# Linear attention: the neighbouring pairs' matmuls in half-size pieces, one to a unit

## The diff under test

The extra work of a pair is put into functions of its own, for the first pair (order as before), for the pairs 1 to 6 (`even_fill`) and for the last pair (`closing_fill`, in which some steps lie a unit later or earlier). In pairs 1 to 6 TensorE's qkv matmuls, output matmuls and the matching VectorE steps are split into halves, one a unit. ScalarE's steps are renumbered to match: the second turned z is copied in unit 11 where it was 12, context in 7 where it was 8, x2 in 12, logits' copies in 13 and 14, where they were 13, 14 and 15. The core of it:

```diff
 # TensorE
-            def make_qk(j, p):
-                for t in two:
+            def make_qk(j, p, parts=two):
+                for t in parts:
...
+            def even_fill(j, q, u, place, finish, after):
+                if u < 4:
+                    if place and u == 3:
+                        pe.wait_ge(s["slots_ready"], j - 1)
+                    make_qk(j + 1, u // 2, (u % 2,))
+                if place and u == 2:
+                    pe.wait_ge(s["qk_ready"], (j + 1) * 4 + 2)
+                    ranks(j - 2)
+                if u in (4, 5):
+                    make_v(j + 1, (u - 4,))
+                if finish and u == 6:
+                    pe.wait_ge(s["v_ready"], turn(j + 1, 1))
+                    turn_context(j - 1, 1 - q)
+                if finish and u in (7, 8):
+                    project(j - 1, (u - 7,))
+                if u == 10:
+                    if finish:
+                        pe.wait_ge(s["o_added"], j)
+                    turn_z(j + 1, 0)
+                if u == 11:
+                    turn_z(j + 1, 1)
+                if finish and u == 12:
+                    pe.wait_ge(s["zT_ready"], (j + 1) * 4 + 4)
+                    turn_x2(j - 1)
+                if finish and u == 13:
+                    router(j - 1)
+                if after and u == 15:
+                    if finish:
+                        pe.wait_ge(s["logits_ready"], j)
+                    turn_x(j + 2)
...
             def pair(j, q, place, finish, prepare, after):
...
-                    if finish and u + early == 15:
+                    if finish and u == 14:
                         turn_logits(j - 1)
                     values(j, q, u)
...
-                    if prepare and u == (7 if opening else 1):
-                        make_qk(j + 1, 0)
-                    if prepare and u == (8 if opening else 3):
-                        make_qk(j + 1, 1)
-                    if place and u == 4:
...
-                        ranks(j - 2)
-                    if prepare and u == (9 if opening else 5):
...
-                        make_v(j + 1)
-                    if finish and u + early == 7:
...
-                        turn_context(j - 1, 1 - q)
-                    if finish and u + early == 8:
-                        project(j - 1)
-                    if prepare and u == (11 if opening else 10):
...
-                        turn_z(j + 1, 0)
-                    if prepare and u == (13 if opening else 12):
-                        turn_z(j + 1, 1)
-                    if finish and u + early == 13:
...
+                    if first(j):
+                        opening_fill(u)
+                    elif prepare:
+                        even_fill(j, q, u, place, finish, after)
+                    else:
+                        closing_fill(j, q, u)
 # VectorE
+            def even_fill(j, q, u, placing, finish, after):
+                if placing and u == 0:
+                    rank_experts(j - 2)
+                if placing and u == 1:
+                    mark_experts(j - 2)
+                if u in (1, 2, 3, 4):
+                    add_bias(j + 1, (u - 1) // 2, ((u - 1) % 2,))
+                if placing and u == 3:
+                    place(j - 2)
+                if u in (5, 6):
+                    add_v_bias(j + 1, 1 - q, (u - 5,))
+                    sum_squares(j + 1, u - 5)
+                if u in (7, 8, 9):
+                    length(j + 1, u - 7)
+                if finish and u in (8, 9):
+                    add_output(j - 1, (u - 8,))
+                if finish and u == 10:
+                    statistics(j - 1, norm2)
+                if finish and u == 11:
+                    norm_scale(j - 1, norm2, shift2, s["x2_ready"], s["norm2_known"])
+                if after and u == 12:
+                    summed(j + 2)
+                    statistics(j + 2, norm)
+                if after and u == 13:
+                    norm_scale(j + 2, norm, shift, s["x_ready"], s["norm_known"])
...
-                    if prepare and u in ((7, 8) if opening else (2, 4)):
-                        add_bias(j + 1, u - 7 if opening else u // 4)
-                    if placing and u == 1:
-                        choose(j - 2)
-                    if placing and u == 5:
-                        place(j - 2)
...
-                    if prepare and not opening and u in (7, 8):
-                        length(j + 1, u - 7)
...
-                    if finish and u + early == 9:
-                        add_output(j - 1)
```

More of the change, by code:

```diff
@@ L1224, in make_qk, with make_v @@
                     ins.then_inc(s["qk_made"], 1)
-            def make_v(j):
-                for p in two:
+            def make_v(j, parts=two):
+                for p in parts:
                     pe.wait_ge(s["qk_ready"], j * 4 + 3 + p)
@@ L1254, in turn_context, with project @@
                     turn_tiles(pe, c, E[p], ctxv[q][:, p * TT:(p + 1) * TT], DC).then_inc(s["ctx_turned"], 1)
-            def project(j):
-                for p in two:
+            def project(j, parts=two):
+                for p in parts:
                     pe.wait_ge(s["ctxT_ready"], turn(j, p))
@@ L1289, in ranks, with opening_fill, closing_fill @@
                 pair_ranks(pe, c, E[1], w, w.hot[:, 0]).then_inc(s["r_made"], 1)
+            def even_fill(j, q, u, place, finish, after):
[28 more added lines that the diff above has]
+                    turn_x(j + 2)
+            def opening_fill(u):
+                if u == 6:
+                    turn_x(1)
+                if u in (7, 8):
+                    make_qk(1, u - 7)
+                if u == 9:
+                    make_v(1)
+                if u in (11, 13):
+                    turn_z(1, u // 13)
+                if u == 15:
+                    turn_x(2)
+            def closing_fill(j, q, u):
+                if u == 4:
+                    ranks(j - 2)
+                if u == 6:
+                    pe.wait_ge(s["slots_ready"], j - 1)
+                    turn_context(j - 1, 1 - q)
+                if u == 7:
+                    project(j - 1)
+                if u == 12:
+                    turn_x2(j - 1)
+                if u == 13:
+                    router(j - 1)
             def pair(j, q, place, finish, prepare, after):
-                early = 0 if prepare else 1
-                opening = first(j)
                 for u in range(UNITS):
@@ L1301, in pair @@
                         scores(j, u + 2)
-                    if finish and u + early == 15:
+                    if finish and u == 14:
                         turn_logits(j - 1)
                     values(j, q, u)
-                    if opening and u == 6:
-                        turn_x(1)
-                    if prepare and u == (7 if opening else 1):
-                        make_qk(j + 1, 0)
-                    if prepare and u == (8 if opening else 3):
-                        make_qk(j + 1, 1)
-                    if place and u == 4:
-                        if prepare:
-                            pe.wait_ge(s["qk_ready"], (j + 1) * 4 + 4)
-                        ranks(j - 2)
-                    if prepare and u == (9 if opening else 5):
-                        if place:
-                            pe.wait_ge(s["slots_ready"], j - 1)
-                        make_v(j + 1)
-                    if finish and u + early == 7:
[L1320 to L1323, removed]
-                        turn_context(j - 1, 1 - q)
-                    if finish and u + early == 8:
-                        project(j - 1)
-                    if prepare and u == (11 if opening else 10):
-                        if finish:
-                            pe.wait_ge(s["o_added"], j)
-                        turn_z(j + 1, 0)
-                    if prepare and u == (13 if opening else 12):
-                        turn_z(j + 1, 1)
-                    if finish and u + early == 13:
[L1334 to L1342, removed]
+                    if first(j):
[4 more added lines that the diff above has]
+                        closing_fill(j, q, u)
             def turn_rows(loads, q):
@@ L1515, in gate_sums, with opening_fill, even_fill, closing_fill @@
                                    accum_out=psum_p[:, n:n + 1]).then_inc(s["prob_ready"], 1)
+            def opening_fill(u):
+                if u in (2, 3):
+                    weigh(1, u - 2)
+                if u == 5:
+                    normed(1)
+                if u == 6:
+                    copy_x(1)
+                if u in (7, 8):
+                    weigh(2, u - 7)
+                if u in (8, 9):
+                    squares(1, u - 8)
+                if u in (11, 13):
+                    copy_z(1, u // 12, 1)
+                if u == 14:
+                    normed(2)
+                if u == 15:
+                    copy_x(2)
+            def even_fill(j, q, u, place, finish, after):
+                if place and u == 2:
+                    gate_sums(j - 2)
```

(118 more changed lines are left out.)

## What the kernel has to compute

```python
h = residual stream after the first experts
z = layernorm(h)
q, k, v = split(z @ w_qkv.T + b_qkv)      # 16 heads of 16
qf, kf = features(q), features(k)         # unit vectors -> 64 features: (p**2) * exp(a*p - s) * w
ctx = causal_sum(qf @ kf.T * v); den = causal_sum(qf @ kf.T)
h = h + (ctx / den) @ w_out.T + b_out
logits = layernorm(h) @ gate_w.T          # router of the second experts: top 1, ranks, slots
...
```

## The kernel as it stood

| what | before |
|---|---|
| median of 3 runs | 1768.6 us |
| profiled execution's own time, and its span | 1760.91 us, 1759.2 us |
| granted TensorE clock, mean of the span | 0.928 |
| TensorE busy | 1512.4 us, 86% |
| VectorE busy | 823.3 us, 47% |
| ScalarE busy | 560.9 us, 32% |
| GpSimd busy | 495.4 us, 28% |
| VectorE, one mask (L1630), one clip (L1618), one weighing (L1623) | 954, 497, 936 ns |
| GpSimd, unit vectors of one sequence (L1071) | 1998 ns |

### One profiled run, no edit

The page is one execution under the profiler, slowest core; times in us unless marked ns, Lnnn a source line. Parts: engine busy times, 40 slices in busy tenths (PEclk is TensorE's granted clock), DMA queues, the critical chain, the costliest instruction groups (busy, mean ns, idle before and its releaser), DMA issues. The chain is left out here.

```text
span 1759.2 us, 23797 instructions
## 1 busy us (share of the span) xinstructions
PE 1512.4 (86%) x7308; PEld 1088.7 (62%) x7309; DVE 823.3 (47%) x2539; ACT 560.9 (32%) x1034; POOL 495.4 (28%) x497
## 2 busy tenths in 40 slices
PE   3687979439999999999989999998999999339995
PEld 2576867416666666666566767675766777217664
DVE  4255556300000000001367778785877776315665
ACT  0233433112222222222344354544444343103332
POOL 5456673310000000003344225241421101203344
PEclk9899989659999999999989999998999998669998
DMA  4301100041222022211011101010100000161331
GB/s 147 120 4 41 34 26 17 22 145 37 87 86 82 28 98 86 74 37 48 26 35 58 63 25 46 5 49 2 49 25 1 25 1 25 47 191 55 97 96 43
DMA packets 62969, 95.99 MB, mean 55 GB/s; under 512 B 13016, under 2 KB 47681, under 8 KB 61858
## 3 DMA queue, kind: packets, MB, share of 16 engines
q1 hardware_dynamic: 44770, 57.75, 10.4%
q0 software_dynamic: 17536, 36.10, 6.3%
q10 hardware_dynamic: 576, 1.05, 0.2%
HBM read 62.98 MB, written 41.20 MB: 59 GB/s over the span
## 5 line engine op out<-in xcount | busy, mean ns | idle before, releaser
L1359 PE MATMUL banks<-lin_xT_area,lin_w_area 128*128 128x512 f32 x512 | 225.7, 598 | 4.4 <-DVE lin_xT_area L1787 3.2
L1368 PE MATMUL banks<-lin_w_area,all_big 128*128 128x256 f32 x1024 | 225.7, 381 | 4.0 <-ACT all_big L1561 3.8
L1368 PEld LDWEIGHTS banks<-lin_w_area,all_big 128*128 128x128 f32 x1024 | 193.2, 190 | 36.0 <-issue 9.5
L1436 ACT ACTIVATE lin_w_area<-banks,all_f_shift,all_f_scale 128x512 f32<-128x512 f32 x128 | 99.5, 777 | 270.5 <-PE banks L1174 270.5
L1561 ACT ACTIVATE all_big<-banks,all_b1T 128x512 f32<-128x512 f32 x128 | 87.7, 687 | 293.8 <-PE banks L1359 293.7
L1359 PEld LDWEIGHTS banks<-lin_xT_area,lin_w_area 128*128 128x128 f32 x512 | 97.5, 192 | 123.4 <-issue 98.7
L450 POOL DMA_INDIRECT early_cat<-in_L_tok_emb_dram,front_row_now x128 | 129.1, 1009 | 83.0 <-issue 43.0
L1791 DVE TENSOR_TENSOR lin_y_area<-banks,lin_b_area 128x256 f32<-128x256 f32 x64 | 27.2, 425 | 245.7 <-PE banks L1368 245.7
L1123 POOL DMA_DIRECT2D out_moe<-lin_y_area x16 | 12.3, 768 | 429.5 <-DVE lin_y_area L1791 429.5
L1630 DVE TENSOR_TENSOR lin_x_area<-banks,all_causal 128x768 f32<-128x768 f32 x128 | 122.0, 954 | 20.3 <-PE banks L1203 8.5
L1623 DVE SCALAR_TENSOR_TENSOR lin_w_area<-lin_w_area,all_f_weight 128x512 f32<-128x512 f32 x128 | 119.8, 936 | 6.2
(11 more groups left out here) (294 smaller groups left out, 2657.4 us busy)
## 6 DMA issues: line engine op xcount, KB each, us to landing
lin_w_area<-in_L_ffn_W_dram SPq DMA_DIRECT2D x16, 1024.0 KB, 8.9
rows_moe<-early_zeros SPq DMA_DIRECT2D x8, 1024.0 KB, 10.3
lin_x_area<-rows_moe SPq DMA_DIRECT2D x16, 512.0 KB, 3.9
out_moe<-lin_y_area POOLq DMA_DIRECT2D x16, 512.0 KB, 3.4
moe_rest<-rows_moe SPq DMA_DIRECT2D x40, 129.0 KB, 2.1
moe_x<-rows_moe SPq DMA_DIRECT2D x40, 128.0 KB, 2.2
all_big<-in_L_ffn_expert_w_dram SPq DMA_DIRECT2D x8, 512.0 KB, 7.5
moe_W<-in_L_ffn_expert_w_dram SPq DMA_DIRECT2D x8, 512.0 KB, 5.8
```

The costliest lines, as they stand in the source:

```text
L1359: ins = pe.matmul(H_BANKS[n % 2], W1[p][:, k, n * P:(n + 1) * P], mxT[q][:, k, :], start=k == 0, stop=k == DC - 1)
L1368: ins = pe.matmul(Y_BANKS[t % 2][:, 0:D], hT[q][:, k, t * P:(t + 1) * P], W2[p][:, k, :], start=k == 0, stop=k == HC - 1)
L1436: act.activation(ex[u % RING][:], F_BANK, ACT.Exp, scale=c.f_scale[:], bias=c.f_shift[:])\
```

## Measured

Run time went up by 1.2%.

The change made the kernel slower: 1789.37 us, median of four runs, against 1766.96 us, the median of four runs of the kernel before (three of them are the ones given above), a ratio of 1.0121 with a 95% interval of 1.0068 to 1.0175.

What follows compares the result with a forecast made beforehand. TensorE was taken as the bound in linear attention, broken by waits for VectorE's masks. Idle time and slow clock saved, 2.5 us for some six pairs, gave 15 us off 1768.6: 1753 us, range 1737 to 1770.

Steps and rivals of the forecast that it cites:

- What bounds the stage: Linear attention: TensorE busy nearly without a break, waiting 20.8 us in 22 places for VectorE's masks, with lower clock behind stops.
- Fewer stops for the masks: Units 9 to 13: part of the stops go, 1 to 2 us idle and about 1 us slow clock a pair.
- the earlier turns of z: Turns of z and x2 a unit earlier give units 9 to 12 a little more TensorE work; no separate size.
- the moves in units 0 to 8: Half-size pieces fill units 0 to 8 and no work is removed; no cost or gain of their own was given.
- GpSimd's collisions: Units 10 to 13: they stay with VectorE's two sets of statistics, so only part of the stops go; no separate size.
- The stated way to a slower end: TensorE and VectorE wait at every piece, or z is late: 3 us a pair more, 1787 us; slower chance 0.12.

## Afterwards

### Why the prediction was wrong

**The main cause.** The change moved the assignment of the expert slots (ten tiny VectorE instructions) from unit 5 to unit 3 of the 16 units of each pair of sequences, and put TensorE's next query and key matmul behind it. In unit 3 GpSimd adds the experts' rows, two adds of 2.35 us, and two of the tiny instructions are held, one until each add ends: the chain takes 5.1 us where it takes 1.8 undisturbed. TensorE stands 2.2 to 2.5 us for it in each of four pairs, 9.1 us in all. With only the slots, and the ranks ahead of them, put back two units later, the kernel took 1761.1 us for 1789.4, 0.9965 of the kernel before. With the slots left in unit 3 and only GpSimd's adds moved away, the chain took 1.8 us, the wait was gone, and the kernel took 1768.4 us. Either edit takes away the slowdown. In the trace, 11.9 of the 14.7 us by which pairs 2 to 5 took longer lie in the part of the pairs that holds the slots.

The Trainium skill, in "SBUF — State Buffer", section "SBUF: two separate sides", says that VectorE and GpSimd share a port pair as an exclusive lock: whichever starts first has it for its whole instruction and the other waits, and on VectorE's side this concerns instructions in a two-port mode, or with two SBUF inputs against a GpSimd instruction that reads SBUF. The trace agrees: the instruction with two SBUF inputs took 2.05 us and ended within 0.05 us of GpSimd's add, while a reciprocal, which has one input, took 0.17 us beside the first add; the instruction held for 1.62 us has one SBUF tensor input, and that it ran in such a mode no run here shows.

**What bounds the stage: right.** It was said that TensorE is busy nearly without a break in the linear attention, that what breaks it are waits for VectorE's masks, and that the clock is lower behind a stop. Its waits for masks were 20.8 us (one more stop of 5.4 us, whose releaser the trace doesn't show, was not counted and stayed), and the clock explains half of what was lost: over pairs 2 to 5 the changed kernel took 14.7 us more, 7.3 standing and 7.4 in the same matmuls at a granted clock of 0.93 for 0.96.

**Fewer stops for the masks: right in kind, too large in size.** One to two us of idle time a pair were to go. The waits for masks fell from 20.8 to 14.0 us, 6.8 us over some six pairs, about 1.1 each; but the earlier turn of x2 (the normed rows for the router) brought a wait of its own, 5.5 us, which the forecast did not have. Even with the slots put back the gain was 0.35%, some 6 us, and not 15. It was also said that the earlier turns of z (the unit vectors of queries and keys) and x2 help, and with the slots in unit 5 they do: with both turns put back as well the kernel took 1.0049 of the kernel before instead of 0.9965.

**The step that failed: the moves in units 0 to 8 were priced at nothing, and no new wait stood in the sum.** The sum counted only what leaves units 9 to 13. The slots were not in it at all. GpSimd's collisions were looked for only with the statistics in units 10 to 13; the one in unit 3 hit a weighing step before (2.87 us for the usual 0.75) without a stop of TensorE, and after the change it hit a chain that TensorE waits for in the same unit. New waits of 9.1 us for the slots and 5.5 us for x2 are more than the 6.8 us won, and the lower clock behind the stops doubled the loss.

**The pieces themselves: no cost where they stand.** With slots, x2 and the second turn of z back in their old units, the kernel took 1775.4 us, 1.0049 of before. Yet the units with the pieces took 51.7 us a pair, 51.8 to 51.9 with the lumps (pair 4, with the stop that has no releaser, aside); most of the loss is in the last third of the pairs, 109.6 us for 105.0 in four pairs, at a lower clock. So the gain of 0.35% with only the slots put back is a sum of two: the rest of the change costs some 0.5%, the earlier turns bring some 0.8%. What costs the 0.5% was not tested; in two of the four pairs a GpSimd add there holds a tiny VectorE step for 2.3 us.

**The stated way to a slower end: its price was right, its reason half.** 1787 us were given for TensorE and VectorE waiting for each other at every piece, or z coming too late. 1789.4 us were measured; but z wasn't late (TensorE's waits for it are the same 1.4 us before and after, all ahead of the first pair), and VectorE's waits at the pieces gave TensorE no new stop. It was mainly one hand-over, the slots, in four pairs, so that the price came out near is luck. That way got a chance of 0.12, and the range ended at 1770.

### What to carry to other kernels

When work is moved to another place in a program, look up what every other engine does at that place, not only the two that the move is meant to balance: a chain of tiny VectorE instructions grew here from 1.8 to 5.1 us beside two GpSimd adds of 2.35 us. Price a wait that moves closer to its producer by the producer's longest duration in the trace of the same surroundings, and leave it one unit of slack. And where the clock falls behind stops, a stop can cost about twice its length, as here (7.3 us of standing, 7.4 of slower work).

### What the runs showed of the hardware that was not expected

VectorE instructions of 4 and 32 elements a partition took 1.62 and 2.05 us instead of 0.17 and 0.19, held until GpSimd's add ended, while instructions that read PSUM ran beside the same add in 0.16 to 0.18 us. The granted clock fell behind short stops: after stops of 0.80 and 0.73 us, 4 us apart, value matmuls took 0.59 us for two instead of 0.38. And the same total of standing left different clocks: at 14.6 us over four pairs one version had 0.95, another 0.93.
